# One store per convolution step, quad rows loaded ahead of the last stores, and GpSimd's sends and outputs in turn

**Trace summary.** How to read it: one execution, slowest core, us unless ns; L and a number is a source line. 1 busy time by engine, 2 the same in 40 slices (tenths; PEclk the granted TensorE clock), 3 DMA queues, 4 the chain that set the end, 5 groups by cost and what they waited for, 6 DMA issues and landing times. The chain is left out here.

```text
span 1286.9 us, 28413 instructions
## 1 busy us (share of the span) xinstructions
PE 1085.1 (84%) x9308; PEld 650.7 (51%) x9309; DVE 808.2 (63%) x1536; ACT 621.8 (48%) x1106; POOL 383.0 (30%) x508
## 2 busy tenths in 40 slices
PE   5587549998849999979879999999985799999696
PEld 2355448984515555546535555544553355555342
DVE  8743124544658888837676666677664588886355
ACT  4622224442516565654255655566542366566364
POOL 2244556662044444435040000000000244444102
PEclk9589779999959999999979999999987699999798
DMA  9578524533812323243000000000044233321002
GB/s 299 187 241 283 145 72 126 164 113 107 272 43 86 96 80 96 74 122 90 0 1 1 0 0 0 0 0 0 0 147 156 70 97 90 94 81 56 1 1 65
DMA packets 164846, 114.37 MB, mean 89 GB/s; under 512 B 16532, under 2 KB 157598, under 8 KB 164786
## 3 DMA queue, kind: packets, MB, share of 16 engines
q1 hardware_dynamic: 160178, 104.67, 27.1%
q0 software_dynamic: 4608, 8.93, 2.0%
HBM read 72.85 MB, written 37.55 MB: 86 GB/s over the span
## 5 line engine op out<-in xcount | busy, mean ns | idle before, releaser
L1647 DVE TENSOR_REDUCE at_mx<-banks 128x12 f32<-128x1536 f32 x128 | 225.1, 1759 | 82.3 <-PE banks L1515 79.6
L1631 ACT ACTIVATE at_p<-banks 128x512 f32<-128x512 f32 x384 | 213.9, 593 | 79.9 <-PE banks L1524 79.3
L1479 POOL TENSOR_SCALAR_AFFINE_SELECT at_p<-at_p 128x512 f32<-128x512 f32 x256 | 162.1, 634 | 252.6 <-ACT at_p L1631 249.9
L1524 PE MATMUL banks<-at_qbl,at_kst 128*128 128x512 f16 x384 | 129.9, 391 | 16.8 <-ACT at_p L1631 15.1
L1470 POOL COPY at_va<-v_all 128x256 f32 (+1 forms) x32 | 12.7, 396 | 312.4 <-PEq L1498 312.4
L1911 PE MATMUL banks<-f_h_hi,w_hi_h 128*128 128x512 f16 x256 | 97.0, 379 | 0.0
L1912 PE MATMUL banks<-f_h_lo,w_hi_h 128*128 128x512 f16 x256 | 97.0, 379 | 0.0
L1913 PE MATMUL banks<-f_h_hi,w_lo_h 128*128 128x512 f16 x256 | 97.0, 379 | 0.0
L494 POOL DMA_INDIRECT expert_outs<-ex_x_lo,rows_back_to x80 | 80.6, 1007 | 40.2 <-issue 23.9
L477 POOL DMA_INDIRECT expert_rows<-xn_tok,slot x64 | 64.1, 1002 | 95.1 <-DVE slot L1040 43.1
L1534 PE MATMUL banks<-at_p,at_va 128*32 128x256 f32 x1024 | 85.5, 394 | 7.4 <-POOL at_p L1479 2.2
(11 more groups left out here) (408 smaller groups left out, 2340.8 us busy)
## 6 DMA issues: line engine op xcount, KB each, us to landing
xnT<-kernel_padded SPq DMA_DIRECT2D x8, 1024.0 KB, 7.7
at_qst<-at_q_stacked SPq DMA_DIRECT2D x32, 256.0 KB, 3.0
at_ksc<-at_k_stacked SPq DMA_DIRECT2D x32, 256.0 KB, 3.3
at_kst<-at_k_stacked SPq DMA_DIRECT2D x32, 256.0 KB, 2.8
at_qbl<-at_q_stacked SPq DMA_DIRECT2D x128, 64.0 KB, 1.9
expert_rows<-ex_h_sb SPq DMA_DIRECT2D x1, 5760.0 KB, 18.3
gate_up_then_rows<-expert_rows SPq DMA_DIRECT2D x20, 260.0 KB, 3.0
ssm_powers<-kernel_padded SPq DMA_DIRECT2D x4, 1024.0 KB
```

Of the source, the lines that this page charges most:

```text
L1479: pool.affine_select(out=blk, in_=blk, compare_op=ALU.is_ge, fill=0.0, base=0, pattern=[[0, 4], [1, P]], channel_multiplier=-1).then_inc(p ...
L1524: pe.matmul(o, kst[m][:, g, kt * P:kt * P + P], qbl[m][:, g, :, qt * P:qt * P + P], start=True, stop=True).then_inc(t_mm, 1)
L1631: act.activation(dst, k.ps[:, T_B[(g * 3 + n) % 2], :].rearrange("p (j q) -> p j q", j=4), ACT.Exp, scale=scale).then_inc(p_ready, 1)
L1647: dve.tensor_reduce(mx[:, :, g * 4:g * 4 + 4].rearrange("p n j -> p j n"), k.ps[:, 0:4, 0:3 * P].rearrange("p j (n t) -> p j n t", t=P), A ...
```

**Starting point.**

- median of 3 runs: 1294.17 us (1292.97 to 1294.33)
- the profiled execution: 1288.62 us, of which the span of instructions is 1286.9
- busy in the span: TensorE 84%, VectorE 63%, ScalarE 48%, GpSimd 30%
- mean clock granted to TensorE: 0.922 of 2.4 GHz

**Task.**

```
xn = layernorm(x)
# scan: a linear recurrence over time, per channel d with 64 states
dA, dB = exp(-exp(log_A) * dt), B_param * dt
h = dA * h + dB * u[t];   y[t] = sum_n(C * h) + D * u[t]
scan = xn + y @ W_out.T + b_out
# experts: the two best of 8 by a softmax gate, and one that all tokens share
out = swiglu(xf, sWg, sWu, sWd) + sum_e w[:, e] * swiglu(xf, Wg[e], Wu[e], Wd[e])
x = x + scan + out
# then three layers: attention + feed-forward, each on layernorm(x)
```

**Patch.** The buffer in DRAM for the convolution's output gets 32 instead of 16 batch places for each channel, so that all 128 partitions of `ysb` go out in one DMA of 256 KB; the 16 upper places of each channel are written and never read. Counts of `y_stored` go from 64 to 16 for a step. SyncE loads the rows of quads 0 to 3 between the stores of steps 13 and 14. GpSimd keeps the landing waits in the first half of the sends and has none after each group in the second half; that half's first choices go first, and then the outputs of quad r (r = 0 to 3) and one of the last four groups of second choices, in turn. The outputs of quads 4 to 19 follow in a loop.

```diff
--- before.py
+++ after.py
@@ -279,7 +279,8 @@
     pick_rows = k.ident[:].rearrange("p (c f) -> p c f", f=32)[:, :, 0:NE]
     lb = k.ps[:, LOGITS, TILES * NE:TILES * NE + NE]
     ahead, totals = (k.ps[:, RANKS, m * TILES * NE:(m + 1) * TILES * NE] for m in range(2))
-    yv = k.yT.rearrange("(s g j) b t -> s j b g t", g=2, j=4)
+    yv = k.yT.rearrange("(s g j) b t -> s (j b) g t", g=2, j=4)
+    assert yv.shape[1] == P
     rates = k.ps[:, RATES, 0:P].rearrange("p (s c) -> p s c", s=2)
     raw = sg
 
@@ -349,9 +350,7 @@
 
             def store_y(s, m):
                 sp.wait_ge(y_copied, s + 3)
-                for j in range(4):
-                    sp.dma_start(yv[sl(s, 1), j].rearrange("s b g t -> (s b) g t"),
-                                 ysb[32 * j:32 * j + BATCH, m]).then_inc(y_stored[m], 16)
+                sp.dma_start(yv[sl(s, 1)].rearrange("s n g t -> (s n) g t"), ysb[:, m]).then_inc(y_stored[m], 16)
 
             def wait_rows(half):
                 for quarter in (2 * half, 2 * half + 1):
@@ -380,11 +379,15 @@
                     sp.wait_ge(c_mm, i * TW + m + 1)
                     toeplitz((i + 1, m))
                     store_y(i * TW + m, m % 2)
-            for s in range(STEPS - TW, STEPS):
+            for s in range(STEPS - TW, STEPS - 2):
                 store_y(s, s % 2)
-            sp.wait_ge(map_ready, IT)
+            wait_rows(0)
+            for q in range(XR):
+                load_rows(q)
+            for s in range(STEPS - 2, STEPS):
+                store_y(s, s % 2)
             for m in range(2):
-                sp.wait_ge(y_stored[m], STEPS // 2 * 64)
+                sp.wait_ge(y_stored[m], STEPS // 2 * 16)
 
             def load_y(c):
                 if c >= 2:
@@ -392,11 +395,9 @@
                 sp.dma_start(yc[:, c % 2].rearrange("d (b t) -> d b t", b=2),
                              k.yT[:, 2 * c:2 * c + 2, :]).then_inc(yc_in[c % 2], 16)
 
+            sp.wait_ge(map_ready, IT)
             load_y(0)
             load_y(1)
-            wait_rows(0)
-            for q in range(XR):
-                load_rows(q)
             arrived, late = k.late[1]
             for q in range(QUADS):
                 if q + XR == HALF_QUADS:
@@ -466,24 +467,22 @@
             pool.wait_ge(ids_set, 7)
             pool.wait_ge(z_ready, TILES)
             pool.wait_ge(rows_blank, 16)
-            def send_rows(n, quarter):
-                at = slice(quarter * TILES // QUARTERS, (quarter + 1) * TILES // QUARTERS)
-                if n:
-                    pool.wait_ge(rows_sent[quarter], TILES // QUARTERS * 16)
+            QT2 = TILES // QUARTERS
+
+            def send_rows(half, group):
+                n, first_tile = group * TPC // HT, half * HT + group * TPC % HT
+                quarter, at = first_tile // QT2, slice(first_tile, first_tile + QT2)
+                pool.wait_ge(slots_ready, n + 1)
+                if n and first_tile % QT2 == 0:
+                    pool.wait_ge(rows_sent[quarter], QT2 * 16)
                     pool.tensor_scalar(z[:, at, DM], z[:, at, DM], float(TOKENS), None, ALU.add).then_inc(id_moved, 1)
                     pool.tensor_copy(z[:, at, DM + 1], weight[:, 1, at]).then_inc(id_moved, 1)
                     pool.wait_ge(id_moved, 2 * quarter + 2)
-                for t in range(at.start, at.stop):
+                for t in range(first_tile, first_tile + TPC):
                     pool.indirect_dma_start(rows_in, bass.IndirectOffsetOnAxis(ap=slot[:, n, t:t + 1], axis=0),
                                             z[:, t, :], None).then_inc(rows_sent[quarter], 16)
-                    if t % TPC == TPC - 1:
-                        pool.wait_ge(rows_sent[quarter], (n * TILES // QUARTERS + t - at.start + 1) * 16)
-
-            for half in range(2):
-                for n in range(2):
-                    pool.wait_ge(slots_ready, n + 1)
-                    for quarter in (2 * half, 2 * half + 1):
-                        send_rows(n, quarter)
+                if not half:
+                    pool.wait_ge(rows_sent[quarter], (n * QT2 + first_tile % QT2 + TPC) * 16)
 
             def send_outs(quad):
                 a, r = quad
@@ -495,11 +494,17 @@
                                             ysc[:, r, b, :], None, bounds_check=2 * TOKENS - 1,
                                             oob_is_err=False).then_inc(out_sent[r], 16)
 
-            with pool.Fori(0, QUADS // 4) as j:
+            GROUPS = 2 * HT // TPC
+            for group in range(GROUPS):
+                send_rows(0, group)
+            for group in range(GROUPS - 4):
+                send_rows(1, group)
+            for r in range(4):
+                send_outs((0, r))
+                send_rows(1, GROUPS - 4 + r)
+            with pool.Fori(0, QUADS // 4 - 1) as j:
                 for r in range(4):
-                    send_outs((j, r))
-            for q in range(QUADS // 4 * 4, QUADS):
-                send_outs(of_four(q))
+                    send_outs((j + 1, r))
 
         @block.scalar
         def _(act):
@@ -567,7 +572,7 @@
                 a, m = step
                 act.wait_ge(c_mm, a * 2 + m + 1)
                 if not isinstance(a, int) or a >= 1:
-                    act.wait_ge(y_stored[m], a * 64)
+                    act.wait_ge(y_stored[m], a * 16)
                 bank = k.ps[:, CB[m], :]
                 back = bass.AP(tensor=bank.tensor, offset=bank.offset + SEQ - 1,
                                ap=[list(bank.ap[0]), [SEQ, 2], [-1, SEQ]])
@@ -2450,7 +2455,7 @@
         k.st, k.mv = k.sb("ln_stats", [P, TILES, 6]), k.sb("ln_mv", [P, TILES, 2])
         k.std, k.rstd, k.z8 = k.sb("ln_std", [P, TILES]), k.sb("ln_rstd", [P, TILES]), k.sb("ln_z", [P, 8, DM])
         k.kpad = nc.dram_tensor("kernel_padded", (DM, KPAD), F32).ap()
-        k.yT = nc.dram_tensor("conv_out", (DM, BATCH, SEQ), F32).ap()
+        k.yT = nc.dram_tensor("conv_out", (DM, 32, SEQ), F32).ap()
         k.stacked = {tag: tuple(nc.dram_tensor(f"{tag}_{n}_stacked", (P, ROWS, BATCH, SEQ), F16).ap() for n in "qk")
                      for tag in ("at1", "at3")}
         k.w, k.loads, k.w_hi, k.w_lo = {}, [], {}, {}
```

**Outcome.** Change in run time: -0.68%.

The changed kernel takes 1282.62 us (median of 4 runs, 1280.51 to 1284.65), beside 1293.6 for the kernel before (4 runs): a ratio of 0.9932, interval 0.9905 to 0.9959. The medians differ by 11.0 us in the first set and 9.1 in the later one, the ratios give 8.8 and 8.9: I take 9 us, with some 3 us of doubt either way. The forecast was 1280.7, a gain of 13.5: direction and place were right, the forecast gain was half as large again as the measured one. The profiled execution took 1280.51 us, of which the span is 1278.7; granted clock 0.926.

What follows compares the result with a forecast made beforehand. Bound: quad 4 idled 19.5 us for quad 0's outputs, which GpSimd sent late, and TensorE 10.6 before quad 0. Quad 9 14.5 us earlier, less 1.0 for adds, is 13.5 off 1294.17: 1280.7, range 1275.5 to 1288 (8 in 10).

Steps and rivals of the forecast that it cites:

- Part 1: Convolution stores, one per step: fewer issues against 128 KB more per step, +0.5 us, ends -2.5 and +5.6.
- Part 2: Quad rows loaded ahead of the last two stores: quad 0 starts at 137.5 instead of 145.28, 7.8 us earlier.
- The clock term: Quad 0, `rows_high` to `copy_out`: TensorE restarted at 137.5 keeps 2.4 GHz, 2 us off 13.8 (between 0 and 3.3).
- Part 3: GpSimd's sends and outputs: outputs begin at 151.7, no rest after; quad 9 at 206.3 instead of 220.84, 14.5 us earlier.
- The adds: Three pairs of VectorE residual adds before quad 9 lengthen GpSimd's issues by 0.34 each, 1.0 us off the gain.
- The rule on locked ports: Two-input VectorE and SBUF-reading GpSimd instructions lock each other out: adds would cost 4.1 instead of 1.0 us.
- The release of 1.4 us: From the end of an output's last issue on GpSimd to the waiting quad's `rows_low`: 1.4 us, used for quad 9.
- No loss later: End of the layer and after: the gain is carried to the layer's end, and what comes after is untouched.
- bytes on the path: Rival, convolution stores: all added bytes count, 5.6 instead of 0.5 us, 1285.8, or 1287.8 with cold clock; chance 0.20.
- late rows: Rival, first half's sends land 7 us later, `wait_rows(0)` holds SyncE, quad 0 at 145.28: gain 3.6, 1290.6; chance 0.08.
- a higher issue price: Rival, GpSimd's 40 issues between S and quad 9 cost 0.6 us more each: 24 us more, 1304.7; chance 0.04.
- Both stalls vanish whole: Rival, stalls before quad 0 and at quad 4: 7.8 + 19.5 = 27.3 us gained, 1266.9; chance 0.04.

Runs made afterwards that it cites:

- run 8: The change without landing waits in either half, all 64 sends ahead of all outputs: 1265.98 us, 0.9798 of the kernel before.
- run 1: The kernel before with only one store per convolution step, SyncE's and GpSimd's order as they were: 1291.61 us, ratio 0.999.
- run 4: The change with four 16-partition stores per step as in the kernel before, early rows and GpSimd's order kept: 1281.63 us, 0.9919 of the kernel before.
- run 12: The change itself again, unaltered, for more runs beside the kernel before: 1282.36 us, ratio 0.9931.
- run 7: The change with the landing waits of the second half's sends kept: 1291.73 us, 1.0006 of the kernel before.
- run 9: The change with the two 192 KB weight loads in SyncE's burst after `wait_rows(1)` moved some quads later: 1282.19 us.

**Why the prediction was right, and where its size was off.**

*What bounds the kernel*: right. Quad 4, and the quads after it, hung on GpSimd; run 8 shows that with GpSimd out of the way no quad waits.

*Part 1, +0.5* (its two terms, 2.7 - 2.4, make 0.3): nothing that can be told, as the sum had it (runs 1 and 4).

*Part 2, quad 0 at 137.5*: 136.44 and 138.17 in the two profiles. **The clock term failed**, 2 us from quad 0's `rows_high` to its `copy_out`. It was 13.8 us before and is 150.58 - 137.10 = 13.5 after, and 13.8 in run 12. TensorE's next two rows after quad 0's transposes, and windows after:

```profile
136.90 0.61 PE L760 MATMUL banks<-w_W_out_beta,gate_p 128*128 128x128 f32 x4
138.74 0.28 PE L812 MATMUL banks<-ex_x_hi,w_hi_g 128*128 128x128 f16 x1 [1.23 <-DVE ex_x_hi L1120]
```

```profile
136.00:138.00 2.00, 1.07 (x8) 0.91 (x8) 0.20 (x1) 0.60 (x1) 1.39 (x3) 1.00 1.05 292
138.00:140.00 2.00, 1.26 (x13) 1.26 (x14) 0.97 (x4) 0.00 (x0) 1.65 (x2) 0.50 1.11 356
140.00:142.00 2.00, 2.00 (x21) 2.00 (x19) 0.38 (x1) 0.62 (x2) 1.44 (x2) 0.65 0.55 198
```

TensorE had stood 2.48 us, worked from 136.44 to 137.51, still at 2.4 GHz, and stood again for 1.23 us, waiting for VectorE's `rows_low`; from 138 the clock was 1.2 GHz, and it came back during 140 to 142. The forecast had the first of the two idle times and not the second. In run 12 the clock was at 1.2 GHz before quad 0 began (0.50 from 136 to 144). The term was also priced too high. In run 7 the clock stayed at 2.4 GHz from 137 on:

```profile
138.00:140.00 2.00, 1.08 (x8) 0.92 (x8) 0.00 (x0) 0.55 (x1) 0.82 (x1) 1.00 1.06 303
```

There the same stretch took 151.98 - 139.45 = 12.5, 1.2 us less than before; that ScalarE and VectorE set the rest of the pace is likely but not shown. A second term was short: from the start of `copy_out` to the first output, put at 1.3, it took 2.0 in both profiles of the change. So S, the start of quad 0's outputs, forecast at 151.7, came at 152.59 and 155.07; in the first the earlier start of quad 0 hid about half of it.

*Part 3, GpSimd's order*: the count was right. From S to the end of quad 5's outputs the sum gives 53.2 us, 54.2 with VectorE's adds; 204.66 + 0.98 - 152.59 = 53.05 was measured. The loop's entry cost nothing (0.6 in the sum). The adds cost 0.86, not 1.0: two sends took 1.39 instead of 0.96 (in run 12 three sends, 1.28 in all). The rule on locked ports (the Trainium skill, SBUF — State Buffer, "Who interferes with whom") would, as I applied it, have made 4.1; the long send began at 171.14, within an add that ran from 171.02 to 171.71, and 0.43 is less than the rest of that one add, so, as far as these two sends show, what is locked out is one instruction at a time and not a pair of adds.

**The release of 1.4 us failed at quad 8**, and with it "`wait_rows(1)`, with a row load and a `load_y` queued behind it on SyncE, costs nothing". The rows landed at 196, as forecast, but the loads behind the wait went out together and held up quad 4's outputs by 2.2 us (runs 9 and 12). So quad 9 followed quad 8 at 209.36, and not quad 5's outputs, which would have let it go at 207.0 (205.64 + 1.4; the forecast with the adds was 207.3). The 2.5 us between the forecast of quad 10 (13.5 us earlier) and the 11.05 are 0.9 of late S, 1.15 that GpSimd made up after it, 2.3 of late release, and 0.4 in the step from quad 9 to quad 10: in this profile GpSimd was in time, and the release is the miss. In run 12 quad 10 was 4.6 us behind the forecast: 3.4 of late S, 0.7 made up, 2.0 of late release (207.58 + 0.98 + 1.4 = 209.96, quad 9 at 211.92); the sums are good to 0.1.

**"No loss later" is not contradicted, and the profiles can't show it**: the 2.8 us of this pair lie within the 7.7 us over which the rest of the program scatters. The base was uncertain too: the later sets gave the kernel before 1290.67 to 1292.27 as medians, from runs between 1284.73 and 1298.2, so that the 1294.17 of three runs was 2 to 3.5 us high as a base. The error of the gain, 13.5 against 9, is the one to learn from.

*Signs.* Quad 0's transposes came 1.0 and 0.8 us after the last `copy_y`, as they were to; quad 10 came at 217.52 and 219.71 and not near 214. The sign of ScalarE's waits over 32 us (31.9, and 33.5 in run 12) tells nothing, since run 4, without the added bytes, has 32.6.

*Rivals.* Neither bytes on the path, nor late rows, nor a higher issue price occurred. "Both stalls vanish whole" at 1266.9 was rightly held unlikely for this change; run 8, which drops the waits of the first half as well, reaches it (1265.98).

**What to carry to other kernels.**

Parts of a change on one chain don't add: find the last link, and price the others as nothing until it is moved (early rows were worth nothing that could be told alone, 9 us once GpSimd was free). An issuing engine that idles ahead of a stretch in which it is the bound has time to spend: move its later work there, and take away waits that no one needs, before work is interleaved. A wait on a queue's issuer can cost twice, as `wait_rows(1)` did here: what stood behind it went out as a burst when it ended, and the burst delayed small transfers that another engine waited for.

**What was not expected of the hardware.**

A 64 KB indirect write from GpSimd, whose release took 1.3 to 1.4 us from the end of its issue, took 3.6 behind 1160 KB of loads, and 1.3 behind 776 KB. The Trainium skill (DMA: Bandwidth & Descriptors, "Anatomy of one DMA — SWDGE (gpsimd) path") fits a time of 2.0 us plus the bytes at 436 KB per us, 2.15 us for such a write (an estimate); issue and release in run 9, 0.98 + 1.3, agree within 0.2, and behind the full burst of run 12, 0.98 + 3.6, they don't.

TensorE's clock did not follow the one long idle time ahead of quad 0. In the profile after it stayed at 1.00 through the 2.48 us and fell at 138, in a second idle time of 1.23 us; in run 12 it was 0.77 in 135 to 136, when the convolution's last matmuls were still at work (to 135.86), and 0.50 in 136 to 138, when TensorE stood. What decides the moment no run here shows.
